# Leading queries on 128 partitions: four products instead of eight, with a step between product and sum

### What is the reference?

```python
h = jnp.concatenate([tok(x, ...), txt], axis=1)          # 64 x 69 x 256
h = h + attn(layernorm(h), W_Q, W_K, W_V, W_O)
h = h + ffn(layernorm(h), w_gate, w_in, w_out)

# attn
attn = jnp.einsum('bhqd,bhkd->bhqk', Q, K) / jnp.sqrt(jnp.float32(HD))
rel = jnp.minimum(pos[None, :] - pos[:, None], 0).astype(jnp.float32)
bias = slopes[:, None, None] * rel[None, :, :]
causal = pos[None, :] <= pos[:, None]
attn = jnp.where(causal[None, None], attn + bias[None], -jnp.inf)
out = jnp.einsum('bhqk,bhkd->bhqd', jax.nn.softmax(attn, axis=-1), V)
```

### What was edited?

The four queries 1 to 4 are put on 128 partitions, two per pass: token 1 or 3 of each sample on partitions 0 to 63, token 2 or 4 on 64 to 127. For this the leading tokens are rounded twice side by side (`xt_hi`, `xt_lo` have an index of two more), keys and values of each of the five tokens are projected onto both halves (128 rows, 512 columns), and a sixth projection makes the queries (256 columns, twice). Four products and four sums are left of eight and eight, of the same 1280 elements per partition. The product with the values writes its terms in the order key, head, dimension, and the sum reads them with a stride. A product and its sum, and the sum and the next product, now stand one step apart. In the prologue VectorE makes the first remainders (`xg_lo`, `xt_lo`, `qs_lo`) ahead of clearing `ptail` and `vtail`, and TensorE waits for the copies of the leading projections after the first scores instead of before.

```diff
-            def lead_project(t):
+            def lead_project(n):
...
+                if n < LEAD:
+                    units = [(lead_bank(n), slice(n * P, (n + 1) * P), slice(D, 3 * D))]
+                else:
+                    units = [(lead_bank(n)[:, k * D:(k + 1) * D], slice((2 * k + 1) * P + B, (2 * k + 2) * P + B),
+                              slice(0, D)) for k in range(LQ)]
+                for dst, tokens, w in units:
                     for c in range(DC):
...
             turn_v(0, 0)
             turn_v(0, 1)
+            lead_project(5)
             pe.wait_ge(pads_ready, 2)
             pe.wait_ge(zeros_ready, 8)
-            pe.wait_ge(lead_in, LEAD)
             scores(0, 0, 0)
+            pe.wait_ge(lead_in, LEAD_UNITS)
...
-            copy(xt_hi[:], feat_tb[:, :, 0:LEAD, :]).then_inc(lead_hi, 1)
+            for u in range(2):
+                copy(xt_hi[:, :, :, u, :], feat_tb[:, :, 0:LEAD, :]).then_inc(lead_hi, 1)
...
# GpSimd, lead_products
-                    out = lprod[:].rearrange("b (h d k) -> b h d k", h=H, k=LEAD)
-                    left = lscore[:, q].rearrange("b k (h o) -> b h o k", o=1).to_broadcast([B, H, HD, LEAD])
-                    right = lqkv[:, :, 2, :].rearrange("b k (h d) -> b h d k", h=H)
+                    out = lprod[:].rearrange("p (k h d) -> p k h d", k=LEAD, h=H)
+                    left = lscore[:, n - LQ].rearrange("p k (h o) -> p k h o", o=1).to_broadcast([P, LEAD, H, HD])
+                    right = lkv[:, :, 1, :].rearrange("p k (h d) -> p k h d", h=H)
...
# GpSimd, group
-                    if is_group(g, 0):
-                        lead_products(step)
-                    if is_group(g, 1) and step >= 2:
-                        lead_products(step + 2)
-                    if is_group(g, 2) and step < 2:
-                        lead_products(step + 6)
+                    if is_group(g, 0) and step % 2 == 0:
+                        lead_products(step // 2)
+                    if is_group(g, 1) and step == 3:
+                        lead_products(2)
+                    if is_group(g, 2) and step == 1:
+                        lead_products(3)
...
# VectorE, lead_sums
-                    out, terms = lqkv[:, q + 1, 0, :], lprod[:].rearrange("b (n k) -> b n k", k=LEAD)
+                    out, terms = lq[:, n - LQ, :], lprod[:].rearrange("p (k n) -> p n k", k=LEAD)
...
# VectorE, group
-                    if is_group(g, 0) and step:
-                        lead_sums(step - 1)
-                    if is_group(g, 1):
-                        if step == 0:
-                            lead_sums(3)
-                            lead_shift()
-                        elif step == 1:
-                            lead_normalise()
-                        elif step == 3:
-                            lead_sums(4)
-                    if is_group(g, 2) and step < 3:
-                        lead_sums(step + 5)
+                    if is_group(g, 0) and step % 2:
+                        lead_sums(step // 2)
+                    if is_group(g, 1) and step == 0:
+                        lead_shift()
+                    if is_group(g, 1) and step == 2:
+                        lead_normalise()
+                    if is_group(g, 2) and step % 2 == 0:
+                        lead_sums(LQ + step // 2)
...
# VectorE, prologue
+            dve.wait_ge(xs_hi, 1)
+            tt(out=xg_lo[:], in0=group_columns(0), in1=xg_hi[:], op=ALU.subtract).then_inc(xs_lo, 1)
+            dve.wait_ge(lead_hi, 2)
+            for u in range(2):
+                tt(out=xt_lo[:, :, :, u, :], in0=feat_tb[:, :, 0:LEAD, :], in1=xt_hi[:, :, :, u, :], op=ALU.subtract
+                   ).then_inc(lead_lo, 1)
+            remainders(0, 0, 0)
             nc.vector.memset(ptail[:], 0.0)
             nc.vector.memset(vtail[:], 0.0).then_inc(tail_zeroed, 1)
...
-            dve.wait_ge(xs_hi, 1)
-            tt(out=xg_lo[:], in0=group_columns(0), in1=xg_hi[:], op=ALU.subtract).then_inc(xs_lo, 1)
-            dve.wait_ge(lead_hi, 1)
-            tt(out=xt_lo[:], in0=feat_tb[:, :, 0:LEAD, :], in1=xt_hi[:], op=ALU.subtract).then_inc(lead_lo, 1)
-            remainders(0, 0, 0)
             remainders(0, 0, 1)
```

More of the change, by code:

```diff
@@ L43 @@
 TAIL = HC * LEAD
+LQ = (LEAD - 1) // 2
+LEAD_UNITS = LEAD + 1
 TAIL_ROWS = 72
@@ L82, in fusion_block @@
         tail_mask = sb("tail_mask", [TAIL, HC])
-        lead_bias = sb("lead_bias", [B, (LEAD - 1) * LEAD * H])
+        lead_bias = sb("lead_bias", [P, LQ * LEAD * H])
         iota = sb("iota", [P, E])
@@ L163, in fusion_block @@
         lead = ExitStack()
[L164 to L171, removed]
+        xt_hi = lead.enter_context(nc.sbuf_tensor("xt_hi", [P, DC, LEAD, 2, B], F32R))
+        xt_lo = lead.enter_context(nc.sbuf_tensor("xt_lo", [P, DC, LEAD, 2, B], F32R))
+        lead.close()
+        lead.enter_context(nc.sbuf_tensor("lead_pad", [P, 2 * 4 * D], F32))
+        lprod = lead.enter_context(nc.sbuf_tensor("lprod", [P, LEAD * D], F32))
+        lq = lead.enter_context(nc.sbuf_tensor("lq", [P, LQ, D], F32))
+        lkv = lead.enter_context(nc.sbuf_tensor("lkv", [P, LEAD, 2, D], F32))
+        lscore = lead.enter_context(nc.sbuf_tensor("lscore", [P, LQ, LEAD, H], F32))
+        lmax = lead.enter_context(nc.sbuf_tensor("lmax", [P, LQ, H], F32))
+        lden = lead.enter_context(nc.sbuf_tensor("lden", [P, LQ, H], F32))
         lead.close()
@@ L315, in fusion_block, with lead_bank @@
         QUARTERS = [(half, sample) for half in range(2) for sample in range(2)]
-        def lead_bank(t):
-            return psum[0:B, (0, 2, 4)[t % 3]:(0, 2, 4)[t % 3] + 2, 0:3 * D // 2]
+        LEAD_BANKS = (PT_BANK, TAIL_BANK, O_BANK, X_BANK)
+        def lead_bank(n):
+            return psum[:, LEAD_BANKS[n % 4], :]
         def hid_tile(n, j, rows=P):
@@ L545, in expert @@
                 last.then_inc(me_ready, 1)
-            def lead_project(t):
[L549 to L554, removed]
+            def lead_project(n):
+                if n == 0:
+                    pe.wait_ge(lead_lo, 2)
+                if n >= 4:
+                    pe.wait_ge(lead_in, n - 3)
+                if n < LEAD:
[4 more added lines that the diff above has]
+                for dst, tokens, w in units:
                     for c in range(DC):
-                        last = mm3(lead_bank(t)[:, half, :], xt_hi[:, c, t, :], xt_lo[:, c, t, :],
-                                   wqkv_hi[:, c, w], wqkv_lo[:, c, w], c == 0, c == DC - 1)
+                        x_hi = xt_hi[:, c].rearrange("p t u b -> p (t u b)")[:, tokens]
+                        x_lo = xt_lo[:, c].rearrange("p t u b -> p (t u b)")[:, tokens]
+                        last = mm3(dst, x_hi, x_lo, wqkv_hi[:, c, w], wqkv_lo[:, c, w], c == 0, c == DC - 1)
                 last.then_inc(lead_proj, 1)
             def lead_turn(g):
-                pe.wait_ge(lead_sum, 2 * (LEAD - 1))
+                pe.wait_ge(lead_sum, 2 * LQ)
                 pe.wait_ge(v_main, (g + 1) * 2 + 2)
@@ L565, in lead_turn @@
                 for c in range(DC):
-                    for t in range(LEAD):
-                        o = lqkv[:, t, 0 if t else 2, c * P:(c + 1) * P]
-                        last = nc.tensor.transpose(psum[:, M_BANK + c, t * B:(t + 1) * B], o, ident[0:B, 0:B])
+                    dims = slice(c * P, (c + 1) * P)
+                    for n in range(LQ):
+                        nc.tensor.transpose(psum[:, M_BANK + c, B + n * P:B + (n + 1) * P], lq[:, n, dims], ident[:])
+                    last = nc.tensor.transpose(psum[:, M_BANK + c, 0:B], lkv[0:B, 0, 1, dims], ident[0:B, 0:B])
                 last.then_inc(lead_turned, 1)
@@ L825, in tokens, with lead_copy @@
                 copy(xg_hi[:], group_columns(g)).then_inc(xs_hi, 1)
[L827 to L830, removed]
+            def lead_copy(n):
+                act.wait_ge(lead_proj, n + 1)
+                dst = lkv[:, n].rearrange("p k d -> p (k d)") if n < LEAD else lq[:].rearrange("p n d -> p (n d)")
+                copy(dst, lead_bank(n)).then_inc(lead_in, 1)
             def group(g, par, e):
@@ L855, in group @@
                             natural(g + 1, 1 - par, 1)
-                    if is_group(g, 1) and step == 0:
+                    if is_group(g, 1) and step == 1:
                         act.wait_ge(lead_chain, 3)
@@ L881, in _ @@
             natural(0, 0, 1)
+            lead_copy(5)
             tokens(1)
@@ L1018, in lead_products @@
                 if n == 0:
-                    pool.wait_ge(lead_in, LEAD)
+                    pool.wait_ge(lead_in, LEAD_UNITS)
                 else:
                     pool.wait_ge(lead_sum, n)
[L1022 to L1026, removed]
+                if n < LQ:
+                    out = lprod[:].rearrange("p (k d) -> p k d", k=LEAD)
+                    left = lq[:, n:n + 1, :].to_broadcast([P, LEAD, D])
+                    right = lkv[:, :, 0, :]
                 else:
```

(33 more changed lines are left out.)

### Where does the old version spend its time?

The page is one execution under the profiler, slowest core; times in us unless marked ns, Lnnn a source line. Parts: engine busy times, 40 slices in busy tenths (PEclk is TensorE's granted clock), DMA queues, the critical chain, the costliest instruction groups (busy, mean ns, idle before and its releaser), DMA issues.

```text
span 825.1 us, 16317 instructions
## 1 busy us (share of the span) xinstructions
PE 736.5 (89%) x5061; PEld 619.9 (75%) x5061; DVE 515.0 (62%) x1352; ACT 403.3 (49%) x1027; POOL 405.9 (49%) x430
## 2 busy tenths in 40 slices
PE   5888687787699999999999999969999999999997
PEld 4777476676678888888888888847777677677774
DVE  2586435466425555555555555438888888888884
ACT  3644345234235555555555556425555455555553
POOL 1344135546633433344444433315767766666776
PEclk9988779778679999999999999979999999999999
DMA  9630000002000202020200202000000000000000
GB/s 291 263 105 0 1 1 1 1 1 102 0 1 8 97 0 102 0 102 0 83 18 0 102 2 103 2 0 8 19 19 19 13 19 21 17 16 17 15 19 23
DMA packets 13783, 33.21 MB, mean 40 GB/s; under 512 B 2218, under 2 KB 8941, under 8 KB 11699
## 3 DMA queue, kind: packets, MB, share of 16 engines
q1 hardware_dynamic: 13750, 32.78, 11.9%
HBM read 28.25 MB, written 4.52 MB: 40 GB/s over the span
## 4 chain that ended last, share of the span: by engine, by line
PE 45%; DVE 22%; issue 14%; POOL 10%; ACT 5%; SPq 2%; DMA 1%; DVEq 1%; POOLq 0%; ACTq 0%
PE psum L395 8%; PE psum L397 7%; PE psum L396 7%; PE psum L543 7%; PE psum L526 3%; POOL kbd_hi L1013 3%; POOL kbd_lo L1013 3%; POOL lprod L1032 3%; DVE kr_lo L1200 3%; PE psum L523 2%; DVE normed L1156 2%; DVE gtmp L1388 2%; PE psum L507 2%; PE psum L480 2%; PE psum L482 2%
## 5 line engine op out<-in xcount | busy, mean ns | idle before, releaser
L1013 POOL TENSOR_TENSOR kbd_hi<-kr_hi,head_mask 128x560 fp32r<-128x560 f32 x64 | 71.9, 1124 | 197.2 <-DVE kr_lo L1200 132.4
L395 PE MATMUL psum<-me,x_h 128*128 128x512 f32 (+1 forms) x280 | 119.0, 425 | 0.1
L920 ACT ACTIVATE scaled<-psum,gtmp 128x256 f32<-128x256 f32 (+1 forms) x210 | 88.2, 471 | 62.8 <-DVE gtmp L1392 38.0
L396 PE MATMUL psum<-me,x_l 128*128 128x512 f32 (+1 forms) x280 | 110.5, 395 | 0.0
L397 PE MATMUL psum<-me,x_h 128*128 128x512 f32 (+1 forms) x280 | 110.3, 394 | 0.0
L526 PEld LDWEIGHTS psum<-v,normed 128*64 128x64 f32 x1024 | 74.5, 144 | 0.0
L526 PE MATMUL psum<-v,normed 128*64 128x34 f32 x1024 | 74.0, 225 | 0.0
L1013 POOL TENSOR_TENSOR kbd_lo<-kr_lo,head_mask 128x560 fp32r<-128x560 f32 x64 | 72.4, 1131 | 0.0
L1071 POOL TENSOR_TENSOR of_l<-feat,of_h 128x256 fp32r<-128x256 f32 (+1 forms) x35 | 30.0, 858 | 82.9 <-ACT of_h L714 82.9
L1216 DVE TENSOR_REDUCE rowmax<-psum 128x8 f32<-128x552 f32 x64 | 46.9, 732 | 38.0 <-PE psum L397 35.8
L495 PE MATMUL psum<-bias_r,bias_l 70*128 70x280 bf16 x128 | 39.0, 305 | 32.2 <-POOL kbd_lo L1013 25.6
(11 more groups left out here) (154 smaller groups left out, 1994.7 us busy)
## 6 DMA issues: line engine op xcount, KB each, us to landing
win_s<-in_w_in SPq DMA_DIRECT2D x8, 1024.0 KB, 4.9
wout_s<-in_w_out SPq DMA_DIRECT2D x8, 1024.0 KB, 6.9
xs<-in_x_t SPq DMA_DIRECT2D x9, 768.0 KB, 7.7
out<-hid SPq DMA_DIRECT2D x69, 64.0 KB, 1.9
hid<-in_base SPq DMA_DIRECT2D x1, 1792.0 KB, 12.4
win_s<-in_w_patch SPq DMA_DIRECT2D x1, 768.0 KB
raw_qkv<-in_w_qkv SPq DMA_DIRECT2D x1, 768.0 KB, 7.8
hid<-in_base SPq DMA_DIRECT2D x1, 256.0 KB, 8.8
```

What stands on the lines that cost most here:

```text
L395: mm(dst, l_hi, r_hi, start=start, stop=False)
L396: mm(dst, l_lo, r_hi, start=False, stop=False)
L920: nc.scalar.activation(scaled[0:rows, e - DVE_E, :], psum[0:rows, e2, (e % 2) * D:(e % 2 + 1) * D], ACT.Copy, scale=gtmp[0:rows, 6 + j, e: ...
L1013: last = nc.gpsimd.tensor_tensor(out=dst[:, c], in0=k, in1=mask, op=ALU.mult)
```

### What were the times without the change?

| what | value |
|---|---|
| device time, three runs | median 824.62 us, 815.7 to 825.52 us |
| profiled execution | 826.87 us, its span 825.1 us |
| busy: TensorE, VectorE, ScalarE, GpSimd | 736.5, 515.0, 403.3, 405.9 us |
| granted TensorE clock, whole span | 0.936 |
| granted clock, 134 to 169 us, 169 to 203 us, 203 to 233 us, 293 to 323 us | 0.82, 0.80, 0.64, 1.00 |
| busy TensorE in the same stretches | 29.69 of 35, 28.61 of 34, 20.03 of 30, 29.32 of 30 us |

### Faster or slower?

The kernel now needs 3.3% less time.

The kernel takes 798.48 us (median of four runs, 790.88 to 803.77) against 823.99 us before: a ratio of 0.9668, 95% interval 0.9574 to 0.9762. The ratio and its interval go by fast runs alone and leave out the 803.77 us run, which was a slow one. The profiled execution took 798.32 us, its span 796.5 us against 825.1 us. The profiled spans divide as follows; a group ends with the remainder of its expert product on VectorE.

What follows compares the result with a forecast made beforehand. The prediction took the order of the work, and no engine, as the bound where the change acts. It took 25 us from groups two and three, 5 from the first and about 1 from the prologue, 31 off 824.6: 794 us, range 783 to 808.

Steps and rivals of the forecast that it cites:

- The groups are bound by the order of the work, through GpSimd.: First three groups: order of work bounds, no engine; GpSimd waits 31.6 us in four products while keys of later scores queue.
- 25 us in the second and third group: Groups two and three, about 29 us over the later groups' pace of 23.2 us each: 25 us of it saved.
- 5 us in the first group: First group, about 35 us from its first scores, 6 to 8 us estimated avoidable: 5 us saved.
- Four products of 12 to 15 us: GpSimd's leading products: four left of eight, an estimated 12 to 15 us instead of 30.4 us.
- The step of distance hides most of the remaining wait: GpSimd: each sum a step before the next product, keys needed next spread ahead; should hide most of the remaining wait.
- About 1 us in the prologue, since the clearing moves out of the way: Prologue: moving the 1.88 us clearing gains about 2 us, doubled tokens and sixth projection give some back; about 1 us saved.
- The 2 us forecast for the first projection: Prologue: the first projection starts about 2 us sooner with the 1.88 us clearing moved.
- 31 us in all, 794 us: Whole kernel: 31 us off 824.6, so 794 us, range 783 to 808; faster by over 2%: 0.87.
- Slower, about 828 us, if all products still wait: Whole kernel: four products wait up to 9.5 us each, strided sums double, prologue loses 4 us: about 828 us; slower: 0.02.

### Why was the prediction right, and where a step of it missed?

The main cause is that GpSimd no longer waits, in a product of the leading queries, for the sum that frees the buffer, while the masked keys that TensorE's next scores need stand behind it in its queue. With nothing but a second product buffer in the kernel before, the eight products unchanged, its waits at the products fell from 31.6 to 0.3 us, TensorE's wait for keys from 18.7 to 0.6 us, and the first three groups from 111.3 to 85.7 us; the whole kernel took 802.21 us (ratio 0.9771). The full change brings the groups to 78.3 us and the kernel to 798.48 us (ratio 0.9668); which of its other parts gives the further 7.4 us was not separated.

- *The groups are bound by the order of the work, through GpSimd.* Right. GpSimd's amount of work is not the bound: with 62.1 us of it the groups took 85.7 us, with 42.0 us of it, but two waits put back by moving two products and two sums one step, they took 92.1 us.
- *25 us in the second and third group.* Forecast from their distance to the pace of the later groups. Measured: 75.2 to 50.9 us, so 24.3.
- *5 us in the first group.* Mis-sized: 36.1 to 27.4 us, so 8.7, of which 4.7 are time without work on TensorE and 4.0 are shorter matmuls.
- *Four products of 12 to 15 us.* They take 10.6 us, since the products with the values fell from 4.69 to 2.37 us each with the new order of their terms. The four sums were priced at 1.48 us each; the two that read with a stride took 2.41.
- *The step of distance hides most of the remaining wait.* Right: 6.4 us are left. With products and sums moved together again, the second product of each pair waited 9.4 and 9.7 us, TensorE's wait for keys rose from 1.6 to 10.9 us, and the kernel took 809.67 us.
- *About 1 us in the prologue, since the clearing moves out of the way.* This step failed: the first scores came 25.2 us after the first rounding instead of 24.7. The 2 us forecast for the first projection came (1.7 us after the rounding instead of 3.7). TensorE then waited 1.25 us for the remainders of the doubled tokens, yet began its last turn (transposition) of the values 20.9 us after the rounding instead of 23.8, so 2.9 us ahead. What was under-priced is what gives it back: the sixth projection, now between that turn and the first scores, took 2.7 us, and the turn 1.6 instead of 0.9, both at a granted clock of 0.50 (the level of 1.2 GHz) where the kernel before had 1.00 in its turn. In the trace with products and sums moved together, whose prologue has the same code, this stretch had a clock of 1.00 and the projection took 1.5 us; the first scores came at 24.4 us. With the clearing put back in front they came at 25.8 us (one run).
- *31 us in all, 794 us.* The time was 798.48 us, inside the range of 783 to 808. In the profile the three groups give 33.0 us; the embedding, which the change doesn't touch, took 4.6 us more in that execution than in the one before. The medians differ by 25.5 us. That 31 lies so near the 32.5 us of groups and prologue is in part luck: the first group gave 3.7 us more than forecast, the prologue 1.5 and the other two groups 0.7 less.
- *Slower, about 828 us, if all products still wait.* The figure doesn't follow from its terms: four waits at the longest, 9.5 us, are 6.4 us more than the 31.6, and with 4 us in the prologue that is 835 us before anything is taken off for shorter products. The case did not come: one product waited.

The prediction left out where half of the gain would be booked. Over the three groups TensorE runs the same 598 matmuls; 15.4 us of the 33.0 are time without work, and 17.6 us are the matmuls themselves, at a mean granted clock of 0.97 instead of 0.77, a mix of the two levels, 1.2 and 2.4 GHz. The second and third group stand at the full level after the change, with TensorE busy 22.8 of 24.5 and 23.1 of 26.4 us. In the kernel before they had 0.80 and 0.71, with 28.6 of 33.4 and 30.8 of 41.8 us. With two waits put back into the kernel after, the first and third group, which hold them, fell to 0.81 and 0.84, and the second, which holds none, stayed at 1.00. So a wait that starves TensorE is paid again in slower matmuls. The Trainium skill's page "TensorE: Matmul & The Clock Gate" (What's actually happening) says that the default is the throttled state and activity releases it; by that rule fewer gaps give the full clock back, and these traces agree.

### What carries over to other kernels?

A side task on an engine that also feeds the bottleneck can be dear by its waits more than by its busy time, as here: look for an instruction of the side task that waits in front of one the bottleneck needs, and give it a second buffer or a step of distance before shortening it. Then count both parts of the gain, the waiting time and the matmuls at a higher clock. Work that a change sets in front of the bottleneck's first use should be priced there, at the clock that the stretch may have: the sixth projection and the slow stretch around it took 3.4 us, more than the 2.9 us gained up to there.

### What did the runs show of the hardware that was not expected?

A subtraction of VectorE with both inputs in SBUF took five times as long as usual while a product of GpSimd ran. Timeline of the kernel before with two product buffers (start us, us, engine, line, instruction):

```profile
181.52 4.71 POOL L1035 TENSOR_TENSOR lprod<-lscore,lqkv 64x1280 f32<-64x1280 f32 x1
...
182.98 3.84 DVE L1246 TENSOR_TENSOR xg_lo<-feat,xg_hi 128x552 fp32r<-128x552 f32 x1 [0.82 <-ACT xg_hi L717]
...
186.20 1.60 POOL L1016 TENSOR_TENSOR kbd_hi<-kr_hi,head_mask 128x560 fp32r<-128x560 f32 x1
```

`xg_lo` takes 0.73 us as a rule (the median of 15 in each trace). Here it takes 3.84 us and ends at 186.82 us, 0.6 us after the product does, and the GpSimd instruction that starts as the product ends, while the subtraction still runs, takes 1.60 us instead of 1.12. The Trainium skill's page "SBUF — State Buffer" (SBUF: two separate sides) calls the port pair that the two engines share an exclusive lock, held by the first for the whole instruction; this trace agrees. The piece lies on the chain of that kernel's second group, which took 31.5 us against 24.5 in the kernel after; how much of the difference is due to it is not shown, as the remainder that marks the group's end stands behind this subtraction on VectorE.

The layout of the terms moves the cost between the engines: written key by key the product fell from 4.69 to 2.37 us, and the sum that reads them with a stride rose from 1.48 to 2.41 us.
